# A transformer block on eight cores: loads from contiguous rows in a new first order, dummy matmuls before the keys, and narrow matmuls in 32-wide groups

## What was changed

The host lays x and the weights out so that each partition's part of a transfer is one contiguous row. The first chunk of x and wk are loaded in four parts each instead of two, x1 comes ahead of the second half of wv, and the small loads of SyncE wait until x0 has landed. TensorE runs 14 dummy matmuls before the first chunk's sums and 14 behind them; sums and sums of squares go part by part. ScalarE loads its table and squares the mean early, and VectorE reorders the first centring. Chunk 1 is normalised one value group earlier. Query norms and denominators, eight matmuls each into the same 16 partitions before, write four groups of 32 partitions with two matmuls each; the expansions read 32 of 128 partitions instead of 16 of 16. The element-wise work between them runs on 128 partitions instead of 16.

```diff
+            def warm(n):
+                for _ in range(n):
+                    t.matmul(B0, ones[:], piece(U, 3, 0), start=True, stop=True)
             def ln1_first():
                 t.wait_ge(S["dve_init"], N_INIT)
-                for dc in range(8):
-                    if dc % 4 == 0:
-                        t.wait_ge(S["d_x0a" if dc == 0 else "d_x0b"], 16)
-                    i = mm(D0, ones[:], blk(xst[0], dc), dc, 8)
-                i.then_inc(S["pe_sum"], 1)
-                for dc in range(8):
-                    if dc % 4 == 0:
-                        t.wait_ge(S["dve_xsq"], 1 + dc // 4)
-                    i = mm(D1, ones[:], piece(U, 0, dc), dc, 8)
+                warm(14)
+                for q in range(5):
+                    if q < 4:
+                        t.wait_ge(S["d_x0" + "abcd"[q]], 16)
+                        for dc in (2 * q, 2 * q + 1):
+                            i = mm(D0, ones[:], blk(xst[0], dc), dc, 8)
+                        if q == 3:
+                            i.then_inc(S["pe_sum"], 1)
+                    if q > 0:
+                        t.wait_ge(S["dve_xsq"], q)
+                        for dc in (2 * q - 2, 2 * q - 1):
+                            i = mm(D1, ones[:], piece(U, 0, dc), dc, 8)
                 i.then_inc(S["pe_ssq"], 1)
+                warm(14)
...
             def key_group(c, j):
                 n = 8 * c + j
-                if n == 0:
-                    t.wait_ge(S["d_wka"], 16)
-                elif n == 4:
-                    t.wait_ge(S["d_wkb"], 16)
+                if c == 0 and j % 2 == 0:
+                    t.wait_ge(S["d_wk" + "abcd"[j // 2]], 16)
...
-                    i = mm(BIG[j % 2], wkb[:, dc * D + j * 128:dc * D + (j + 1) * 128],
+                    i = mm(BIG[j % 2], wkb[:, j // 2 * 2048 + dc * 256 + j % 2 * 128:
+                                               j // 2 * 2048 + dc * 256 + j % 2 * 128 + 128],
                            piece(U, c, dc), dc, 8)
                 i.then_inc(S["pe_k"], 1)
...
             def key_norms(c):
@@ -298,8 +310,12 @@
                 t.wait_ge(S["act_nk"], NC1)
                 if c > 0:
                     t.wait_ge(S["act_e1"], c)
+                else:
+                    t.wait_ge(S["d_obq"], 16)
                 for j in range(8):
-                    i = mm(D0[0:16, :], obkb[:, 16 * j:16 * (j + 1)], blk(sqb, j), j, 8)
+                    a, g = divmod(j, 4)
+                    i = mm(D0[32 * g:32 * g + 32, :], obqb[:, 32 * a:32 * a + 32], blk(sqb, j), a, 2)
                 i.then_inc(S["pe_nq"], 1)
...
             def denom(c):
                 if c == 0:
-                    t.wait_ge(S["act_sc"], 2)
+                    t.wait_ge(S["act_sc"], 4)
                     t.wait_ge(S["dve_ssb"], NC1)
                 else:
                     t.wait_ge(S["dve_den"], c)
                 t.wait_ge(S["act_qt"], 8 * c + 8)
                 for p in range(8):
-                    i = mm(D1[0:16, :], scols[:, 16 * p:16 * (p + 1)], piece(qt, c, p), p, 8)
+                    a, g = divmod(p, 4)
+                    i = mm(D1[32 * g:32 * g + 32, :], scols[:, 32 * p:32 * (p + 1)],
+                           piece(qt, c, p), a, 2)
                 i.then_inc(S["pe_den"], 1)
...
-                t.matmul(EXP[p % 2], expfb[:, p * 128:(p + 1) * 128], rRb[c % 2][:], start=True,
-                         stop=True).then_inc(S["pe_ex"], 1)
+                rows = slice(32 * (p % 4), 32 * (p % 4) + 32)
+                t.matmul(EXP[p % 2], expfb[rows, p * 128:(p + 1) * 128], rRb[c % 2][rows, :],
+                         start=True, stop=True).then_inc(S["pe_ex"], 1)
...
-                    if c == 0 and k == 3:
+                    if c == 0 and k == 2:
                         ln1_sum(1)
                         ln1_ssq(1)
...
             s.wait_ge(S["dve_init"], N_INIT)
+            s.activation(out=first[:], in_=cst[:, 0:1], func=AF.Ln)
             mean(0)
+            s.activation(out=msq[:], in_=D0, func=AF.Square,
+                         scale=cst[:, 0:1]).then_inc(S["act_m0"], 1)
             rstd(0)
...
                 key_norms(c)
                 value_copy(c, 2)
                 key_exp(c, 0)
-                value_copy(c, 3)
                 if c == 0:
                     mean(1)
+                value_copy(c, 3)
                 value_copy(c, 4)
-                key_exp(c, 1)
                 if c == 0:
                     rstd(1)
+                key_exp(c, 1)
                 value_copy(c, 5)
                 value_copy(c, 6)
                 key_exp(c, 2)
...
+                            for k in range(2):
+                                s.copy(out=sc_v[rows, k, :, :, k, a],
+                                       in_=ssb[rows, 4 * k:4 * k + 4, None].broadcast_to(
+                                           [64, 4, 8])).then_inc(S["act_sc"], 1)
...
             def variance(c):
                 v.wait_ge(S["pe_ssq"], c + 1)
-                v.wait_ge(S["dve_msq"], c + 1)
+                if c == 0:
+                    v.wait_ge(S["act_m0"], 1)
+                else:
+                    v.wait_ge(S["dve_msq"], c)
                 v.scalar_tensor_tensor(out=Vt[:], in0=D1, scalar=cst[:, 0:1], in1=msq[:],
                                        op0=OP.mult, op1=OP.subtract).then_inc(S["dve_var"], 1)
...
-                v.tensor_add(rD[:], D1[0:16, :], rE[c % 2][:]).then_inc(S["dve_den"], 1)
+                v.tensor_add(rD[:], D1, rE[c % 2][:]).then_inc(S["dve_den"], 1)
...
-            for h in range(2):
-                v.wait_ge(S["d_x0a" if h == 0 else "d_x0b"], 16)
-                a = blk(xst[0], 4 * h, 4)
-                v.tensor_mul(piece(U, 0, 4 * h, 4), a, a).then_inc(S["dve_xsq"], 1)
-            v.wait_ge(S["dve_init"], N_INIT)
-            mean_square(0)
+            init(piece(U, 3, 0), 0.0)
+            for q in range(4):
+                v.wait_ge(S["d_x0" + "abcd"[q]], 16)
+                a = blk(xst[0], 2 * q, 2)
+                v.tensor_mul(piece(U, 0, 2 * q, 2), a, a).then_inc(S["dve_xsq"], 1)
+            def first_center(dc):
+                v.tensor_sub(blk(xst[0], dc), blk(xst[0], dc), Mt[0][:]).then_inc(S["dve_sub"], 1)
+            v.wait_ge(S["act_mean"], 1)
+            first_center(0)
+            first_center(1)
             variance(0)
-            v.wait_ge(S["dve_xsq"], 2)
-            for dc in range(8):
-                v.tensor_sub(blk(xst[0], dc), blk(xst[0], dc), Mt[0][:]).then_inc(S["dve_sub"], 1)
+            for dc in range(2, 6):
+                first_center(dc)
             v.wait_ge(S["act_rstd"], 1)
             for dc in range(8):
                 v.wait_ge(S["dve_sub"], dc + 1)
                 v.tensor_mul(piece(U, 0, dc), blk(xst[0], dc), Rt[0][:]).then_inc(S["dve_u"], 1)
+                if dc < 2:
+                    first_center(6 + dc)
...
             for j in range(8):
                 key_square(0, j)
+            x_square(1)
             key_exponent(0, 0)
-            x_square(1)
             key_exponent(0, 1)
             mean_square(1)
             variance(1)
...
-            x0v = cols8(xst[0].ap())
-            load(x0v[:, 0:4], xT_r[:, 0:4, 0:C1], "d_x0a")
-            load(x0v[:, 4:8], xT_r[:, 4:8, 0:C1], "d_x0b")
-            load(cols8(wkb.ap())[:, :, 0:512], wqkvT_r[:, :, 1024:1536], "d_wka")
-            load(cols8(wkb.ap())[:, :, 512:1024], wqkvT_r[:, :, 1536:2048], "d_wkb")
+            for q in range(4):
+                load(blk(xst[0], 2 * q, 2), rows(xs, 0)[:, 1024 * q:1024 * q + 1024],
+                     "d_x0" + "abcd"[q])
+            for q in range(4):
+                load(wkb[:, 2048 * q:2048 * q + 2048], rows(wk, q), "d_wk" + "abcd"[q])
             load(obkb[:], obk, "d_obk")
             load(rf2b[:], rf2, "d_rf")
-            load(cols8(wvb.ap())[:, :, 0:512], wqkvT_r[:, :, 2048:2560], "d_wva")
-            load(cols8(wvb.ap())[:, :, 512:1024], wqkvT_r[:, :, 2560:3072], "d_wvb")
-            load(cols8(xst[1].ap()), xT_r[:, :, C1:2 * C1], "d_x1")
+            load(wvb[:, 0:4096], rows(wv, 0), "d_wva")
+            load(xst[1][:], rows(xs, 1), "d_x1")
+            load(wvb[:, 4096:8192], rows(wv, 1), "d_wvb")
+            load(obqb[:], obq_h, "d_obq")
             load(expfb[:], expf_h, "d_expf")
...
-            load(cols8(xst[0].ap()), xT_r[:, :, 2 * C1:3 * C1], "d_x2")
-            load(cols8(wqb.ap()), wqkvT_r[:, :, 0:1024], "d_wq")
+            load(xst[0][:], rows(xs, 2), "d_x2")
+            load(wqb[:], wq, "d_wq")
             g.wait_ge(S["dve_u"], u_done(1))
             g.wait_ge(S["pe_sum"], 2)
-            load(cols8(xst[1].ap()), xT_r[:, :, 3 * C1:4 * C1], "d_x3")
...
         def sp_prog(q):
+            q.wait_ge(S["d_x0d"], 16)
             q.dma_start(out=bout[:], in_=bout_h).then_inc(S["d_bias"], 16)
             q.dma_start(out=b1s[:], in_=b1_h).then_inc(S["d_bias"], 16)
             q.dma_start(out=b2s[:], in_=b2_h).then_inc(S["d_bias"], 16)
...
```

(107 more changed lines are left out.)

## The computation

```python
x = x + attn(layernorm(x))
x = x + relu(layernorm(x) @ W1 + b1) @ W2 + b2          # 1024 -> 4096 -> 1024
# attn, 16 heads of 64:
q, k, v = split_heads(x @ w_qkv.T)
f = lambda z: exp(z @ rf.T / 8 - norm(z))                # 64 random features
kv  = sum over tokens of f(k)[:, None] * v               # 64 x 64 per head
den = f(q) @ (sum over tokens of f(k))
out = (f(q) @ kv) / (den + 1e-6); return out @ w_out.T + b_out
```

## Baseline

| | |
|---|---|
| time, median of 3 runs | 779.77 us (778.42 to 780.6) |
| the profiled execution: time, span of its slowest core | 780.45 us, 778.1 us |
| TensorE matmuls busy | 754.2 us (97%), x3856 |
| VectorE, ScalarE, GpSimd busy | 266.1, 211.2, 24.4 us |
| chain that ended last | PE 92%, DMA 5%, DVE 1%, POOL 1%, issue 1% |
| moved by DMA | 46.88 MB |
| mean granted TensorE clock, eight cores | 0.994 to 0.996 |

### Profiler output for the unedited kernel

One profiled execution on the slowest core, in us unless ns is written; L12 is line 12 of the kernel. 1 busy time (PEld: TensorE's weight loads), 2 busy tenths in 40 slices (PEclk: granted clock), 3 DMA queues, 4 the chain that ended last, 5 costly groups with the idle time before them and its releaser, 6 DMA issues.

```text
span 778.1 us, 9817 instructions; the slowest of 8 cores (775.8 to 778.1 us)
## 1 busy us (share of the span) xinstructions
PE 754.2 (97%) x3856; PEld 344.9 (44%) x3856; DVE 266.1 (34%) x322; ACT 211.2 (27%) x293; POOL 24.4 (3%) x34
## 2 busy tenths in 40 slices
PE   3889999999999999999999999999999999999997
PEld 1345555554433344444444444444444444444443
DVE  2445545234446689822301302203103103013013
ACT  1234435344555533332031030130120220220210
POOL 4000000000000000000000000000000000000000
PEclk9899999999999999999999999999999999999999
DMA  8998003094300033330024150033420051603014
GB/s 115 152 165 118 1 1 109 9 179 140 109 1 1 1 55 56 54 55 1 1 40 68 17 92 1 1 54 55 61 48 0 1 80 29 108 38 153 28 55 162
DMA packets 30219, 46.88 MB, mean 60 GB/s; under 512 B 1488, under 2 KB 17872, under 8 KB 30176
## 3 DMA queue, kind: packets, MB, share of 16 engines
q0 software_dynamic: 23280, 29.46, 25.4%
q1 hardware_dynamic: 6896, 16.80, 6.0%
HBM read 67.33 MB, written 8.39 MB: 97 GB/s over the span
## 4 chain that ended last, share of the span: by engine, by line
PE 92%; DMA 5%; DVE 1%; POOL 1%; issue 1%; ACT 0%; DVEq 0%; ACTq 0%; POOLq 0%
PE PA L170 30%; PE PB L170 21%; PE PD L170 20%; PE PC L170 17%; DMA xst<-xT 5%; PE PB L349 1%; PE PC L312 1%; PE PC L259 1%; DVE M_bf L768 0%; PE PB L323 0%; ACT q_c L554 0%; POOL wk_bf L955 0%; POOL wv_bf L955 0%; POOL xst L955 0%; DVE u L695 0%
## 5 line engine op out<-in xcount | busy, mean ns | idle before, releaser
L170 PE MATMUL PB<-u,qt_sb 128*128 128x512 bf16 x512 | 115.7, 379 | 0.0
L170 PE MATMUL PA<-u,qt_sb 128*128 128x512 bf16 x512 | 115.7, 379 | 0.0
L170 PE MATMUL PC<-wq_bf,qt_sb 128*128 128x512 bf16 x512 | 115.7, 379 | 0.0
L170 PE MATMUL PD<-wq_bf,qt_sb 128*128 128x512 bf16 x512 | 115.7, 379 | 0.0
L682 ACT ACTIVATE wq_bf<-PB,b_sb 128x1024 bf16<-128x1024 f32 x32 | 35.6, 1113 | 265.9 <-PE PB L170 265.9
L942 DVE TENSOR_TENSOR x_sb<-x_sb,PC 128x1024 f32<-128x1024 f32 x24 | 29.3, 1222 | 200.1 <-PE PC L170 200.1
L170 PEld LDWEIGHTS PB<-u,qt_sb 128*128 128x128 bf16 x512 | 50.2, 98 | 60.3
L170 PEld LDWEIGHTS PA<-u,qt_sb 128*128 128x128 bf16 x512 | 50.2, 98 | 60.3
L170 PEld LDWEIGHTS PD<-wq_bf,qt_sb 128*128 128x128 bf16 x512 | 50.0, 98 | 60.5
L170 PEld LDWEIGHTS PC<-wq_bf,qt_sb 128*128 128x128 bf16 x512 | 50.0, 98 | 60.5
L170 PE MATMUL PA<-u,wk_bf 128*128 128x512 bf16 x256 | 59.9, 392 | 4.1 <-DVE u L845 4.1
(11 more groups left out here) (97 smaller groups left out, 531.7 us busy)
## 6 DMA issues: line engine op xcount, KB each, us to landing
qt_sb<-w POOLq DMA_DIRECT2D x16, 1024.0 KB, 10.2
x_sb<-xT SPq DMA_DIRECT2D x4, 2048.0 KB, 10.6
outT<-ostg SPq DMA_DIRECT2D x16, 512.0 KB, 2.7
xst<-xT POOLq DMA_DIRECT2D x3, 1024.0 KB, 30.5
wk_bf<-wqkvT POOLq DMA_DIRECT2D x2, 1024.0 KB, 19.4
wv_bf<-wqkvT POOLq DMA_DIRECT2D x2, 1024.0 KB, 32.7
wq_bf<-wqkvT POOLq DMA_DIRECT2D x1, 2048.0 KB, 43.9
woutT_bf<-woutT POOLq DMA_DIRECT2D x1, 2048.0 KB, 16.9
```

Of the source, the lines that this page charges most:

```text
L170: return t.matmul(out, lhsT, rhs, start=k == 0, stop=k == n - 1)
```

## Expected

TensorE was taken to bound the kernel from the first value groups on, loads and the first normalisation the first 54 us. 779.8 less 7 (start) and 9 (groups) gave 763.8; predicted 764 us, range 755 to 775.

## On the chip

Faster: a run takes 2.3% less time than it did.

The changed kernel takes 762.25 us (median of 4 runs, 762.08 to 762.54), the kernel before beside it 780.18 us. The ratio is 0.9774, 95% interval 0.9757 to 0.9791: faster by 17.9 us. The profiled execution took 762.38 us, its slowest core's span is 760.5 us, and TensorE is busy for 746.4 us of it (98%).

What follows compares the result with a forecast made beforehand.

Steps and rivals of the forecast that it cites:

- 7 us for the start: Up to the fifth value group: gain 5 us at the old load rate, 10 with faster long rows; 7 taken.
- 9 for the groups: Query norms, denominators and expansions: overlap saves 9 us over four chunks, pairs 2, shape changes return 1 to 2.
- 1.2 us were assumed for the sixteen matmuls: Denominators and norms per chunk: 3.55 us becomes about 1.2 if four matmuls into different 32-partition groups overlap.
- changes of array shape: In the groups on TensorE: switching array shape gives back 1 to 2 us of the saving.
- the 2 us that were assumed: Expansions: sixteen pairs save perhaps 0.15 us each, 2 us in all.
- The last of the first six megabytes: Start's loads: wv's second half, now last, lands near 49 us at the old rate, near 41 a quarter faster.
- TensorE's own work up to the fifth value group: Start: keys from about 17.5 to 31.5 us, fifth value group reached near 44, if the loads allow it.
- two bounds: Start: gain of 5 us if loads keep the old rate, 10 if longer rows move a quarter faster.
- That what is saved arrives at the end: Behind the changed parts: everything stays bound by TensorE, so what is saved arrives at the end.
- The case for slower: Groups run one after another, some 40 shape changes drain 0.1 us each, start delayed: about 783 us; slower 0.03.
- the later first key: In the case for slower, at the start: the dummies delay the first key; no separate size given.

Runs made afterwards that it cites:

- the three other kernels with the same start: The changed kernel with the groups undone (775.08 us), with the group matmuls in another order (763.14 us), and with all eight in one group (775.86 us).
- the short runs: Changed kernel with every load of x and the weights cut back into runs of 512 or 1024 float32, same order and parts: 765.83 us, ratio 0.9818.

## Afterwards

### Why the prediction was right

The prediction was 764 us, with 755 to 775 as its range, from 7 us for the start and 9 for the groups. The time is 762.25, 17.9 us less than the kernel before beside it. The mechanism of the groups was right, that of the start in the main. That the number came so close is in part luck: the groups gave some 3 us more than was forecast, the start 1 to 2 less.

- **Main cause: the groups.** Of the 17.9 us, 12 to 13 come from query norms, denominators and expansions. With these alone put back the kernel takes 775.1 us. They gain because four groups of 32 output partitions work side by side: with the same 32-column matmuls all in one group it takes 775.9 us, and sixteen matmuls last 3.56 us again, where four groups take 0.98. Eight of them start within 0.2 us of one another in four groups, and over 1.5 us in one. The Trainium skill, page "TensorEngine Tiling (Array Packing)", section "Theoretical Speedup", gives up to 4x for a dimension of 32 or less. The traces agree for output columns, with 3.55 to 0.98 us, 3.6x; that the width alone gives nothing is what the 3.56 us in one group show.
- **The term that was mis-sized** is that one: 9 us were forecast, 12 to 13 came. 1.2 us were assumed for the sixteen matmuls, and 1 to 2 us were taken off for changes of array shape. The sixteen take 0.98 with their changes of shape included: a quarter of 3.55 would be 0.89, so a change can cost about 0.1 at most. The kernel before paid as much: eight narrow matmuls took 1.82 us there, eight wide ones 1.73. So nothing had to be taken off. The eight that stand alone give 1.27 each, and the expansions gave the 2 us that were assumed.
- **The start: 7 us forecast, 5 to 6 measured.** The fifth value group starts 6.0 us sooner on the mean of the eight cores (46.7 for 52.75); in the three other kernels with the same start it is 5.0 to 5.5 (47.3 to 47.7), and with the groups undone the kernel is still 5.0 us ahead (775.1 for 780.1). The size was nearly right, two of its steps were not. The last of the first six megabytes was put at 41 us if longer rows move a quarter faster, and near 49 if they do not; it lands at 46.3 on the mean, 4% sooner than before. And TensorE's own work up to the fifth value group was put at 44 us; it took 46.7, since the first key came at 18.6 instead of 17.5 and the keys took 15.6 us instead of 14, the first three waiting 0.3 to 0.8 us each for VectorE. The forecast took the middle of two bounds, and both were off; that the loads (46.3) and TensorE (46.7) then met near that middle is luck.
- **What the start hangs on** is a row of landings that TensorE reaches with little to spare. In the changed kernel, on the mean of the cores, the first half of the value weights lands at 33.7 us and is used at 34.2, chunk 1's x at 39.9 and 40.7, the second half of the weights at 46.3 and 46.7. With the old order of loads, and chunk 1 normalised one value group later as before, the kernel takes 767.5 us, which is what the groups alone would give (780.3 less 12.3): TensorE waits 2.8 to 4.5 us for chunk 1's x, and on six of eight cores its sums then run more slowly (granted clock 0.66 to 0.83 from 46 to 56 us). With the short runs alone it takes 765.8, with waits of 0.5 to 3.0 us for the first half of the value weights on every core and for chunk 1's x on half of them. Without the dummies it takes 764.3, with slower first keys; only 1.1 of these 2.1 us lie in the start, where kernels with the same start differ by 1.0, so what the dummies are worth is not shown. The prices of order and rows, 5.3 and 3.6 us, already add up to more than the start gained: with so little to spare, each part that is taken away brings a wait that the others cannot hide.
- **That what is saved arrives at the end** held. On the mean of the eight cores the first FFN matmul comes 17.6 us sooner (308.9 for 326.5), and the kernel is 17.9 us faster. The case for slower, groups one after another with a drain at every change of shape, did not come. Its 783 us are not quite the sum of its parts: 779.8 and 40 changes at 0.1 us are 783.8, with nothing yet for the later first key.

What the early table load and the finer parts of x0 are worth by themselves was not tried, nor why the expansions of the first two chunks cost 0.41 to 0.52 us a pair and those of the last two mostly 0.32.

### What to carry over

Where several narrow matmuls stand one behind another on a busy TensorE, give each 32 output partitions of its own, or let each read its own 32 input partitions: the gain is in being side by side, not in being narrow. At the start of a kernel, order the loads by when TensorE asks for them before making them quicker, and set each landing beside the moment of its first use. When several parts of a change keep the same engine just supplied, undoing them one by one gives prices that do not add up. Read a start on all cores: here the slowest core alone showed x0 landing half a microsecond sooner, and a wait of 2.4 us for x1 with short runs, where the mean of the cores shows no gain for x0 and most of the waiting elsewhere. And know how far kernels with the same start differ (1.0 us here) before giving a price to a small part of it.

### What was not expected of the hardware

- The order inside the groups does not matter: with two matmuls of the same group behind each other sixteen took 0.99 us, going round the groups 0.98.
- Contiguous rows cut the software queue's packets from 23280 to 5040, but a megabyte of FFN weights landed in 10.0 us (median) after 10.2, and in 8.7 to 10.5 in the other kernels with long rows. What fell was GpSimd's issuing time of such a load, from 740 to 886 ns to 527 to 535 ns.
- A wait of 2.8 to 4.5 us on TensorE mostly cost more than itself. Behind the wait for chunk 1's x with the old order, eight matmuls took 2.75 to 3.57 us on six of eight cores, and on the other two, after waits of 2.8 and 3.8 us, the 1.89 that they take without a wait.
